# One-hots of every second half moved from DVE to ACT, and an eviction moved ahead of an exponential

## The edit

In the recurrence ACT's `put_x1(g - 3)` comes ahead of `decay_matrix(g + 1, 1)` in each step. In the output stage the one-hots of even halves are made by DVE as before, into one buffer in place of two, at the tiles with T % 8 == 4. Those of odd halves are made by ACT tile by tile, as |column - token| and then Relu(1 - that), one activation per tile of the loop. TensorE waits for the one of the two that made its one-hot.

```diff
--- before.py
+++ after.py
@@ -650,10 +650,10 @@
                 normalise(g + 9)
             if valid(g + 10) and g % 2 == 0:
                 input_variances(g + 10)
+            if valid(g - 3):
+                put_x1(g - 3)
             if valid(g + 1):
                 decay_matrix(g + 1, 1)
-            if valid(g - 3):
-                put_x1(g - 3)
             if 0 <= n < nb and g % 4 == 0:
                 log_sigmoid(n)
             if 0 <= n < nb and g % 4 == 2:
@@ -1256,7 +1256,9 @@
     avt = [sb(f"av_t{p}", [P, HP, 2, P]) for p in range(2)]
     aot = [sb(f"ao_t{p}", [P, KC, POS, 2 * NE]) for p in range(2)]
     ao = [spare[:, p].rearrange("p h b -> p (h b)") for p in range(4)]
-    hot = [sb(f"hot{p}", [P, 4, P]) for p in range(2)]
+    dist = sb("distance", [P, P])
+    even_hot = sb("even_hot", [P, 4, P])
+    odd_hot = sb("odd_hot", [P, 4, P])
     xt = [sb(f"x1_half{r}", [P, 4, E]) for r in range(XR - 1)] + [
         vall[:, 0].rearrange("p h i d -> p (h i d)").rearrange("p (q e) -> p q e", e=E)]
     zt = [sb(f"z{r}", [P, E]) for r in range(ZR)]
@@ -1274,7 +1276,7 @@
     t0_done, t1_done, av_done = sem("t0_done"), sem("t1_done"), sem("av_done")
     at_full, at_read = sem("at_full"), sem("at_read")
     p_full, p_read, r_full, r_read = sem("p_full"), sem("p_read"), sem("r_full"), sem("r_read")
-    hot_done, z_full, z_read = sem("hot_done"), sem("z_full"), sem("z_read")
+    dist_done, even_done, odd_done, z_full, z_read = sem("dist_done"), sem("even_done"), sem("odd_done"), sem("z_full"), sem("z_read")
     ve_done, rs_done, square_done = sem("ve_done"), sem("rs_done"), sem("square_done")
     zg_done, xb_done, out_done = sem("zg_done"), sem("xb_done"), sem("out_done")
     x_in = [sem(f"x_in{r}") for r in range(XR)]
@@ -1386,6 +1388,17 @@
                 act.wait_ge(z_full, T - 3)
             nc.scalar.activation(ao[T % 4], r_ps[:], ACT.Copy, scale=sgs[:, T:T + 1]).then_inc(r_read, 1)
 
+        def mark(T, part):
+            H, q = divmod(T, 4)
+            i = 4 * (H // 2) + q
+            if part == 0:
+                after(act, odd_done, i)
+                nc.scalar.activation(dist[:], tokid[:], ACT.Abs, bias=colv[:, T:T + 1], scale=-1.0).then_inc(dist_done, 1)
+            else:
+                act.wait_ge(dist_done, i + 1)
+                after(act, z_full, T - 7)
+                nc.scalar.activation(odd_hot[:, q, :], dist[:], ACT.Relu, bias=1.0, scale=-1.0).then_inc(odd_done, 1)
+
         def square(T):
             H, q = divmod(T, 4)
             act.wait_ge(z_read, T + 1)
@@ -1406,6 +1419,10 @@
                 put_projection((T + LEAD) // 2)
             if T >= 0 and T % 32 in (0, 4, 8, 12) and T // 32 + 1 < NC:
                 put_sums(4 * (T // 32 + 1) + T % 32 // 4)
+            q, part = divmod((T + 3) % 8, 2)
+            U = T + 7 - (T + 3) % 8 + q
+            if 4 <= U < TILES:
+                mark(U, part)
 
     @block.tensor
     def _(pe):
@@ -1451,9 +1468,14 @@
 
         def scatter(T):
             pe.wait_ge(r_read, T + 1)
-            pe.wait_ge(hot_done, T // 4 + 1)
+            H, q = divmod(T, 4)
+            if H % 2:
+                pe.wait_ge(odd_done, 4 * (H // 2) + q + 1)
+            else:
+                pe.wait_ge(even_done, H // 2 + 1)
+            hot = odd_hot if H % 2 else even_hot
             after(pe, z_read, T - 1)
-            nc.tensor.matmul(z_ps[T % 2][:], hot[T // 4 % 2][:, T % 4, :], ao[T % 4], start=True, stop=True).then_inc(z_full, 1)
+            nc.tensor.matmul(z_ps[T % 2][:], hot[:, q, :], ao[T % 4], start=True, stop=True).then_inc(z_full, 1)
 
         for n in range(4):
             sums_by_head(n)
@@ -1499,8 +1521,8 @@
             full = [P, 4, P]
             if H >= 2:
                 dve.wait_ge(z_full, 4 * (H - 1))
-            vec.tensor_tensor(hot[H % 2][:], tokid[:].unsqueeze(1).broadcast_to(full),
-                              colv[:, 4 * H:4 * H + 4].unsqueeze(2).broadcast_to(full), ALU.is_equal).then_inc(hot_done, 1)
+            vec.tensor_tensor(even_hot[:], tokid[:].unsqueeze(1).broadcast_to(full),
+                              colv[:, 4 * H:4 * H + 4].unsqueeze(2).broadcast_to(full), ALU.is_equal).then_inc(even_done, 1)
 
         def add(T):
             H, q = divmod(T, 4)
@@ -1530,7 +1552,6 @@
             attend(n)
         dve.wait_ge(gain_set, 1)
         mark(0)
-        mark(1)
         for u in range(1, 8, 2):
             put_projection(u)
         for T in range(TILES + BEHIND):
@@ -1540,8 +1561,8 @@
                 add(T)
             if T >= BEHIND:
                 finish(T - BEHIND)
-            if T % 4 == 3 and T // 4 + 2 < HALVES:
-                mark(T // 4 + 2)
+            if T % 8 == 4 and T // 4 + 1 < HALVES:
+                mark(T // 4 + 1)
 
 
 def program(nc, x, ctx, consts, gate_w, gate_b, out_w, wg, wqkv, bqkv, wo_in, vecs, out, x1_dram):
```

## The program it belongs to

```python
# recurrence: per sequence and head, log_D from the cumulated log gates
D = exp(log_D - max_log_D)
C = (q @ k.T) / sqrt(dh) * D
h = (C / (normalizer + EPS)) @ v
x1 = x + headnorm(h) * out_w
# experts: h = layernorm(x1); s: position (512), b: sequence (32)
probs = softmax(h @ Wg); idx = sort(top_k(probs over sequences, 2))
q, k, v = hg @ Wq + bq, ...           # hg: h gathered by idx
av = softmax(q @ k.T * scale, axis=1) @ v
ao = av @ Wo + bo
outs = zeros.at[b_ids, tok].add(ao)   # scatter to the tokens by idx
y = h + outs
out = x1 + (y - mean(y)) * rsqrt(var(y) + 1e-5) * ln_g + ln_b
```

## Baseline

| what | value |
|---|---|
| median of 3 runs | 1764.92 us (1760.19 to 1766.95) |
| the profiled execution, its own time | 1758.67 us |
| its span in the trace | 1756.9 us |
| PE / DVE / ACT / POOL busy, share of the span | 88% / 77% / 66% / 70% |
| 1480 to 1500 us: PE / DVE / ACT / POOL busy, of 20.00 us | 19.35 / 20.00 / 18.25 / 14.62 |
| 1500 to 1520 us: the same | 18.57 / 18.33 / 17.48 / 19.55 |
| 1560 to 1580 us: the same | 19.07 / 20.00 / 18.08 / 15.37 |
| 1600 to 1620 us: the same | 17.33 / 17.31 / 16.12 / 18.86 |
| 1700 to 1720 us: the same | 13.96 / 20.00 / 12.18 / 14.57 |

### Profiler output for the unedited kernel

One profiled execution on the slowest core, in us unless ns is written; L12 is line 12 of the kernel. 1 busy time (PEld: TensorE's weight loads), 2 busy tenths in 40 slices (PEclk: granted clock), 3 DMA queues, 4 the chain that ended last, 5 costly groups with the idle time before them and its releaser, 6 DMA issues. The chain is left out here.

```text
span 1756.9 us, 58211 instructions
## 1 busy us (share of the span) xinstructions
PE 1550.4 (88%) x21967; PEld 1260.3 (72%) x22095; DVE 1345.8 (77%) x2826; ACT 1153.6 (66%) x2775; POOL 1235.7 (70%) x1235
## 2 busy tenths in 40 slices
PE   4899999999999999999999999769999969898983
PEld 3677777777777777777777777569999945555541
DVE  2578877877887787788778777768777357999998
ACT  3677777777777777777777776513334338888873
POOL 1477677777777767776776777846887528979664
PEclk9899999999999999999999999979999979999998
DMA  6132222223222222322222210174565353777777
GB/s 224 41 105 94 93 92 93 92 97 101 97 93 92 92 92 93 103 99 92 92 92 92 95 66 33 44 278 117 169 202 156 98 120 94 219 216 228 229 217 215
DMA packets 82020, 217.72 MB, mean 124 GB/s; under 512 B 13136, under 2 KB 14544, under 8 KB 72784
## 3 DMA queue, kind: packets, MB, share of 16 engines
q1 hardware_dynamic: 71504, 180.42, 32.9%
q0 software_dynamic: 10240, 33.56, 6.6%
HBM read 146.82 MB, written 67.11 MB: 122 GB/s over the span
## 5 line engine op out<-in xcount | busy, mean ns | idle before, releaser
L315 POOL TENSOR_TENSOR rec_hn<-rec_hn,rec_out_w 128x512 f32<-128x512 f32 x128 | 199.8, 1561 | 180.1 <-DVE rec_hn L741 180.1
L293 POOL TENSOR_TENSOR rec_hrs<-rec_harg,rec_minus_half 128x8 f32<-128x8 f32 x128 | 253.8, 1983 | 10.0
L539 ACT ACTIVATE rec_d<-rec_l_ps 128x512 f32<-128x512 f32 x256 | 150.5, 588 | 41.7 <-PE rec_l_ps L447 41.3
L707 DVE TENSOR_TENSOR rec_c<-rec_s_ps,rec_d 128x512 f32<-128x512 f32 x256 | 164.5, 684 | 17.0 <-PE rec_s_ps L423 16.7
L1005 PE MATMUL exp_q_ps<-exp_wqkv,exp_rows_t 128*128 128x192 f32 x1024 | 177.1, 326 | 0.0
L1336 POOL TENSOR_TENSOR out_x_half<-out_x_half,ln_b 128x512 f32<-128x512 f32 x104 | 132.9, 1284 | 55.9 <-DVE out_z L1512 55.2
L956 POOL DMA_INDIRECT exp_x_rows<-x_scratch,rowid x128 | 135.3, 1057 | 45.6 <-issue 24.2
L761 DVE TENSOR_TENSOR rec_x_ring<-rec_x_ring,rec_hn 128x512 f32<-128x512 f32 x128 | 88.6, 692 | 100.5 <-POOL rec_hn L315 100.0
L1005 PEld LDWEIGHTS exp_q_ps<-exp_wqkv,exp_rows_t 128*128 128x128 f32 x1024 | 165.4, 190 | 0.1
L1065 ACT ACTIVATE exp_rows_t<-exp_t_ps 128x512 f32<-128x512 f32 x128 | 69.4, 594 | 139.6 <-PE exp_t_ps L993 139.6
L467 PE MATMUL rec_o_ps<-rec_v_one,rec_c 128*64 128x65 f32 x4096 | 151.9, 225 | 7.9 <-DVE rec_c L707 7.9
(11 more groups left out here) (217 smaller groups left out, 4370.6 us busy)
## 6 DMA issues: line engine op xcount, KB each, us to landing
rec_x_ring<-in_x SPq DMA_DIRECT2D x128, 256.0 KB, 2.8
rec_ctx_ring<-in_ctx SPq DMA_DIRECT2D x128, 256.0 KB, 3.0
x_scratch<-rec_x_ring SPq DMA_DIRECT2D x128, 256.0 KB, 2.0
out_x_half<-x_scratch SPq DMA_DIRECT2D x104, 256.0 KB, 4.9
out<-out_x_half SPq DMA_DIRECT2D x104, 256.0 KB, 5.6
exp_wqkv<-in_wqkv SPq DMA_DIRECT2D x4, 1536.0 KB, 7.9
v_all<-x_scratch SPq DMA_DIRECT2D x24, 256.0 KB, 5.1
out<-v_all SPq DMA_DIRECT2D x24, 256.0 KB, 5.6
```

The source lines that it names most:

```text
L293: nc.gpsimd.tensor_tensor(hrs[:, G % 2], harg[:, G % 2], mhalf[:], ALU.pow).then_inc(hrs_done, 1)
L315: nc.gpsimd.tensor_tensor(h, h, w8[:], ALU.mult).then_inc(hw_done, 1)
L539: nc.scalar.activation(dst[:].rearrange("p k s -> p (k s)"), l_ps[:], ACT.Exp).then_inc(l_read, 1)
L707: vec.tensor_tensor(cmat[e][:].rearrange("p k s -> p (k s)"), s_ps[e][:], dmat[e][:].rearrange("p k s -> p (k s)"), ALU.mult).then_inc(c_d ...
```

## Timing with the edit

About level: a run takes 0.45% less time than it did.

The changed kernel took 1754.03 us (median of 7 runs, 1750.34 to 1759.67) against 1762.71 us before, measured again beside it (7 runs, 1760.19 to 1766.95). The ratio is 0.9955, with a 95% interval of 0.9937 to 0.9974: about 8 us faster, where 22 were forecast (1764.9 to 1743 us).

The account below looks back on a forecast made before the run. TensorE's order was taken to bound the recurrence, the longer stage; DVE was nearly full in many stretches of the output stage. From 1764.9 us, 18 us (recurrence) and 4 us (output stage) were subtracted: 1743 us, range 1726 to 1760.

Parts of the forecast that it names:

- TensorE's wait for x1's eviction would shrink by about 26 us: Recurrence: with the eviction ahead of the second exponential, about 26 of 35 us of TensorE's wait over 128 steps go.
- The forecast's way to a slower kernel: Late second exponential cancels the recurrence's gain; ACT limits the output stage, costing 10 us: 1775 us; slower by over 0.5%: 0.08.
- Other waits of TensorE would take back 6 to 10 us, leaving 18: Recurrence: TensorE's other waits, on DVE and ACT, take back 6 to 10 us, so about 18 us are gained.
- The output stage would gain 4 us, capped by ACT, GpSimd and TensorE: Output stage: DVE gives up 19.5 us of comparisons, but nearly full ACT, GpSimd and TensorE cap the gain at 4 us.
- ACT as the limit of the output stage: Output stage, part of the slower case: ACT becomes the limit and costs 10 us; slower by over 0.5%: 0.08.
- the 26 to 36 us estimated: Output stage: ACT's 128 added activations over 128x128 at 0.2 to 0.28 us each, 26 to 36 us together.

## Review

### Why the prediction was wrong

The forecast was 1743 us, 18 us less from the recurrence and 4 us less from the output stage. The measured 1754.0 us lies inside the range of 1726 to 1760, and the direction was right, but that says little, since the range reached from a gain of 5 us to one of 39. The gain was about 8 us (ratio 0.9955, 0.9937 to 0.9974) in place of 22. The main cause of the measured gain is the recurrence's swap: with it alone the kernel took 1751.85 us (ratio 0.9947, 0.9924 to 0.9969). Moving the one-hots from DVE to ACT added nothing. What was missing of the forecast is about 9 us in the recurrence, where TensorE waited for something else instead, and 4 us in the output stage, where the transfers set the pace.

- **TensorE's wait for x1's eviction would shrink by about 26 us: right.** It fell from 27.9 to 6.8 us in 101 steps, 21.1 x 128/101 = 26.7 us for all 128. The second exponential starts 0.78 us after the scores do, where it started 0.30 us after them before the change, and it is still in time for DVE, as forecast: DVE's wait ahead of its first product stayed at 0.19 us. The forecast's way to a slower kernel, an exponential that comes too late, did not come about.
- **Other waits of TensorE would take back 6 to 10 us, leaving 18: the first step that failed.** The recurrence became 8.1 us shorter in the changed kernel and 9.3 us with the swap alone, so about 17 to 19 us were taken back. In the 101 steps TensorE's wait for GpSimd's sum of the log gates rose from nothing to 10.5 us and its wait for DVE's rows ahead of the logarithms from 8.8 to 11.5 us, scaled to 128 steps 13.3 and 3.4 us; the last two groups of four steps also took 1.4 to 2.9 us longer. Of each group of four steps two had had the wait for the eviction, 0.35 and 0.74 us. In the first, TensorE's cumulated sums of the log gates start 2.60 us after its scores, before as after the change: they stand at the end of the chain of ACT's log-sigmoid and GpSimd's sum, and ACT does the log-sigmoid behind both operations that were swapped. So TensorE now idles 0.40 us at this place, and the interval from the product on DVE to that of the next chunk stayed at 10.44 us. In the second, 0.27 us of the 0.74 remained and 0.11 us came back at DVE's rows, and the interval went from 8.23 to 7.86 us. That the chain of the log-sigmoid held the first is shown by a run: when, on top of the swap, two of its four small activations were also moved ahead into idle time of ACT, the sums started 2.22 us after the scores, the interval fell to 10.05 us and the kernel took 1737.81 us (ratio 0.9868, 0.9851 to 0.9885). The forecast took the sum of a wait as nearly the gain, without following what TensorE needed next in each of the steps.
- **The output stage would gain 4 us, capped by ACT, GpSimd and TensorE: the second step that failed.** The stage took 333.2 us before and 333.8 after. DVE did get ahead, by 6.8 us at tile 80, but lost it all from there on, waiting 13.2 us for loads of x1 (1.1 us before). SyncE stores a half (four tiles), waits for it to land, loads into the freed buffer and only then stores the next. From the store of half 4 to that of half 24 this loop took 9.47 us per half before and 9.58 after, where DVE's tiles took 9.26 us per half before (tiles 16 to 96). The five buffers had just outlasted that difference; a faster DVE uses them up sooner. The forecast named engines alone as caps and left out the queue of transfers. With each store issued ahead of the load, so that SyncE does not wait for its landing, and with the same bytes, the changed kernel took 1744.21 us (ratio 0.9904, 0.9884 to 0.9924). With half of the stores left out the one-hots' move was worth 12 us (1735.74 against 1747.88 us), three times the 4 us forecast: the engines would have allowed more than was forecast, and the transfers allowed nothing.
- **ACT as the limit of the output stage, in the forecast's way to a slower kernel: not so.** Its added activations took 45.1 us by their durations, more than the 26 to 36 us estimated, since one took 399 or 306 ns and not 200 to 280; that estimate came from a row over 32 columns, a quarter of the size. ACT was 96% busy from 1460 to 1600 us. Yet with 120 of the 128 left out the kernel took 1754.11 us, the same. This holds where the transfers set the pace; with half of the stores left out ACT was busy for 78.46 of 80 us, and whether it was then the limit was not tried.

The Trainium skill, "DMA: Bandwidth & Descriptors", section "Anatomy of one DMA — SWDGE (gpsimd) path", puts a fixed cost of about 2.0 us on a DMA issued by GpSimd, most of it the wait until the last byte's write is confirmed. It also says that a semaphore wait happens on the issuing sequencer before dispatch. The transfers here are issued by SyncE, and the trace agrees with the second point: 4.2 to 4.8 us pass on SyncE between the end of a store's issue and the next load, which goes out 0.02 us after the last store has landed. No run here splits this time into bytes and receipt.

What stays open: whether the 8.9 us of waits for loads that were left with each store ahead of its load are a matter of bytes, how much a deeper ring of buffers would give, and what the remaining 0.27 us of the wait in the second kind of step are worth. There the eviction of x1 is queued on ACT behind an activation for the input's variance that waits 0.51 us for DVE; moving it ahead of that one was not tried.

### What to carry to other kernels

A wait taken off an engine is worth only what the next wait in the same step leaves of it (here 26.7 us of waits gave 8 to 9 us): follow, for each kind of step, what that engine consumes next, and compare the interval of that step and not the sum of the waits. Where a stage streams through a ring of buffers, put the queue that issues the transfers on the list of limits beside the engines: work out issue, landing and issue per buffer (here 9.5 us, against DVE's 9.3 us before the change), since a deep ring hides for dozens of tiles that the loop is no faster. Where a load reuses the buffer of a store, let it reuse one whose store was issued a half earlier, and issue it behind the next store: here this took 0.5% off the kernel.

### What the runs showed of the hardware

The transfers of the output stage, 2.1 MB per half in DMAs of 256 KB, kept the DMA engines busy for 0.77 of the time at 220 GB/s in the changed kernel and for 0.93 at 233 GB/s with each store ahead of the load (1600 to 1680 us). So a busy share of 0.77 went with a stage that the transfers held, as the rest was the closed loop's own wait. SyncE took longer over whichever four DMAs came second: 1.7 us for loads and then 3.2 to 3.3 us for stores in the changed kernel, 2.7 to 3.1 us for stores and then 3.0 to 3.2 us for loads with the store first. ACT's activations over 128x128 took 399 ns with the bias from a column and 306 ns with a constant one, against 688 ns for the eviction of rows over 128x512 with a scale from a column.
